# Second pipeline of a four-layer graph network: VectorE's scaling moved to the head of its step, half of the output scaling moved from ScalarE to GpSimd

**Trace summary.** One profiled execution on the slowest core, in us unless ns is written; L12 is line 12 of the kernel. 1 busy time (PEld: TensorE's weight loads), 2 busy tenths in 40 slices (PEclk: granted clock), 3 DMA queues, 4 the chain that ended last, 5 costly groups with the idle time before them and its releaser, 6 DMA issues. The chain is left out here.

```text
span 2802.5 us, 46205 instructions
## 1 busy us (share of the span) xinstructions
PE 2262.2 (81%) x12335; PEld 1598.5 (57%) x12335; DVE 2135.2 (76%) x7999; ACT 1785.0 (64%) x3624; POOL 2109.2 (75%) x1659
## 2 busy tenths in 40 slices
PE   2999999999999999988971465666998889487874
PEld 1767667676666666766751454533666666344442
DVE  3777777777777777888863699957899999488886
ACT  2788887887777777544531477743788888433331
POOL 5899999989999998577782587758757773457775
PEclk9999999999999999999985688878999999787786
DMA  3434332222222211133337666625456664201110
GB/s 72 93 103 115 108 96 87 80 65 62 63 62 63 62 59 51 35 40 40 45 39 222 205 195 200 182 82 162 154 180 201 199 198 168 80 23 34 35 37 24
DMA packets 289688, 281.61 MB, mean 100 GB/s; under 512 B 52607, under 2 KB 201455, under 8 KB 289450
## 3 DMA queue, kind: packets, MB, share of 16 engines
q1 hardware_dynamic: 246249, 234.17, 27.2%
q0 software_dynamic: 43200, 44.70, 8.3%
HBM read 137.89 MB, written 142.34 MB: 100 GB/s over the span
## 5 line engine op out<-in xcount | busy, mean ns | idle before, releaser
L621 POOL TENSOR_TENSOR rn<-chv,mhalf 128x4 f32<-128x4 f32 (+2 forms) x368 | 738.7, 2017 | 289.5 <-DVE chv L1654 135.0
L874 PE MATMUL pm<-Wf,gT 128*128 128x128 f32 x3936 | 459.5, 275 | 0.0
L874 PEld LDWEIGHTS pm<-Wf,gT 128*128 128x128 f32 x3936 | 451.3, 192 | 12.9 <-issue 12.9
L842 PE MATMUL pm3a<-w_n,Wf 128*128 128x512 f32 x492 | 264.2, 619 | 21.7 <-ACT gT L1048 21.4
L1127 ACT ACTIVATE w_n<-pT,cols 128x512 f32<-128x512 f32 x123 | 95.6, 777 | 245.1 <-PE pT L807 245.1
L842 PE MATMUL pm3b<-w_n,Wf 128*128 128x512 f32 x492 | 251.2, 592 | 0.0
L807 PE MATMUL pT<-ident,w_xh 128*128 128x128 f32 x1032 | 167.2, 286 | 97.7 <-DVE w_xh L1390 46.5
L807 PEld LDWEIGHTS pT<-ident,w_xh 128*128 128x128 f32 x1032 | 119.2, 143 | 180.2 <-DVE w_xh L1390 73.3
L1048 ACT ACTIVATE gT<-pm3a,bf1c 128x512 f32<-128x512 f32 x246 | 167.3, 680 | 52.3 <-PE pm3a L842 52.3
L1052 ACT ACTIVATE oB<-ub,ynm 128x128 f32<-128x128 f32 x392 | 181.2, 489 | 0.0
L1384 DVE SCALAR_TENSOR_TENSOR rn<-chs,rn 128x4 f32<-128x4 f32 x127 | 22.3, 176 | 201.4 <-POOL rn L621 201.4
(11 more groups left out here) (340 smaller groups left out, 6330.5 us busy)
## 6 DMA issues: line engine op xcount, KB each, us to landing
table_y<-oB SPq DMA_DIRECT2D x97, 256.0 KB, 2.0
xin<-in_x_dram SPq DMA_DIRECT2D x66, 256.0 KB, 2.7
table_c<-oA SPq DMA_DIRECT2D x65, 256.0 KB, 2.0
out_dram<-s2b SPq DMA_DIRECT2D x65, 256.0 KB
table_y<-X SPq DMA_DIRECT2D x51, 256.0 KB, 4.0
gT<-table_y SPq DMA_DIRECT2D x38, 256.0 KB, 4.2
xin<-table_b SPq DMA_DIRECT2D x34, 256.0 KB, 3.3
table_b<-s2b SPq DMA_DIRECT2D x33, 256.0 KB
```

Of the source, the lines that this page charges most:

```text
L621: return POOL.tensor_tensor(out, in_, mhalf[:, 0:in_.shape[-1]], ALU.pow)
L842: pe.matmul(pm3[c % 2][:], Wf1[:, c * P:(c + 1) * P], f(w["n2"][:]), start=True, stop=True).then_inc(mm3_done, 1)
L874: mm = pe.matmul(pm4[:, r * D:(r + 1) * D], gT[:, c, r * P:(r + 1) * P], Wf2[:, c, :], start=(c == 0 and r == 0), stop=(c == 3), skip_grou ...
```

**Starting point.**

| what | value |
|---|---|
| time, median of 3 | 2803.38 us (2800.11 to 2809.32) |
| profiled execution: its own time, its span | 2804.76 us, 2802.5 us |
| PE busy in the span | 2262.2 us (81%) |
| DVE busy | 2135.2 us (76%) |
| POOL busy | 2109.2 us (75%) |
| ACT busy | 1785.0 us (64%) |

**Task.**

```python
# third layer, from the batch normalisation on
h = relu((h - mean) * rsqrt(var + BN_EPS) * gamma + beta)
x = layernorm(x + (x + relu(h @ W2.T + b2)))
# fourth layer: agg is zero for a node without incoming edges
agg = segment_sum(alpha[:, None] * v[src], dst)
x = layernorm(x + (agg + x @ Wskip + bskip))
```

**Change tried.** VectorE's step now begins with the scaling of group s-6, and the sums and statistics follow in their old order. GpSimd scales tiles 2 and 3 of each output group, with a new semaphore `c_out_pool`; ScalarE scales tiles 0 and 1. The store, the reuse of `z5` and the reuse of the factors wait for both. In GpSimd's step the tiles stand after the root and before the gathers. Before the pipeline, the semaphore `c_skip` is merged into `c_ready`, which now counts to 3.

```diff
@@ SyncE
                     sp.wait_ge(c_out, n + 1)
+                    sp.wait_ge(c_out_pool, n + 1)
                     store_rows(sp, a["out"], Group(n // 2, n % 2, "N"), o3[n % 3]).then_inc(c_ost[n % 3], 16)
@@ GpSimd
                     pool.wait_ge(c_var, 5 * (i + 1))
                     ge(pool, c_xc, min(2 * i - 2, K2))
                     ge(pool, c_out, min(2 * i - 8 - EG, NG))
+                    ge(pool, c_out_pool, min(2 * i - 8 - EG, NG))
                     inverse_root(rn[:, i % 2, 0, :], vv[:]).then_inc(c_pow, 1)
+                if q.out is not None:
+                    k, n = q.out, q.out - EG
+                    pool.wait_ge(c_nm, k // 2 + 4)
+                    ge(pool, c_ost[n % 3], 16 * (n // 3))
+                    b, at0 = (k // 2 + 1) % 2, 8 + R * (k % 2)
+                    for r in (2, 3):
+                        last = POOL.tensor_scalar(o3[n % 3][:, r, :], z5[n % 5][:, r, :], rn[:, b, 0, at0 + r:at0 + r + 1],
+                                                  rn[:, b, 1, at0 + r:at0 + r + 1], ALU.mult, ALU.add)
+                    last.then_inc(c_out_pool, 1)
                 for t in (2 * q.s, 2 * q.s + 1):
@@ TensorE and ScalarE
-            pe.wait_ge(c_ready, 1)
+            pe.wait_ge(c_ready, 3)
-            act.wait_ge(c_ready, 1)
+            act.wait_ge(c_ready, 3)
@@ ScalarE
-                    for r in range(R):
+                    for r in range(2):
                         last = A.activation(o3[n % 3][:, r, :], z5[n % 5][:, r, :], ACT.Identity,
@@ VectorE
+                if q.norm is not None:
+...
                 if q.sum is not None:
...
                 if q.skip is not None:
                     n = q.skip - EG
                     dve.wait_ge(c_mm3, n + 1)
                     ge(dve, c_out, n - 4)
+                    ge(dve, c_out_pool, n - 4)
                     V.tensor_tensor(z5[n % 5], pm4[:].rearrange("p (r d) -> p r d", r=R), bcast(bsr), ALU.add).then_inc(c_z, 1)
                 if q.sum is not None:
...
-                if q.norm is not None:
...
                 if q.skip is not None:
...
```

More of the change, by code:

```diff
@@ L433, in build @@
         c_z, c_st2, c_var, c_pow, c_nm, c_out = sem("c_z"), sem("c_st2"), sem("c_var"), sem("c_pow"), sem("c_nm"), sem("c_out")
-        c_est, own_got, c_ready, c_skip = sem("c_est"), sem("own_got"), sem("c_ready"), sem("c_skip")
+        c_out_pool = sem("c_out_pool")
+        c_est, own_got, c_ready = sem("c_est"), sem("own_got"), sem("c_ready")
         XST = [16 * len(range(k, NG, 3)) for k in range(3)]
@@ L1586, in _ @@
             dve.wait_ge(mid["mm"], mid.at("mm", EG))
-            V.tensor_scalar(W1T[:], W1T[:], one_e2, None, ALU.mult).then_inc(c_skip, 1)
-            V.tensor_tensor(Ws[:], Ws[:], ident[:], ALU.add).then_inc(c_skip, 1)
-            dve.wait_ge(c_skip, 2)
+            V.tensor_scalar(W1T[:], W1T[:], one_e2, None, ALU.mult).then_inc(c_ready, 1)
+            V.tensor_tensor(Ws[:], Ws[:], ident[:], ALU.add).then_inc(c_ready, 1)
+            dve.wait_ge(c_ready, 2)
             dve.wait_ge(bns["ready"], BN_DONE)
@@ L1596, in step2 @@
                     V.tensor_scalar(newd_edge[:], newd_i[:], float(-N), 0.0, ALU.add, ALU.max).then_inc(setup_dve, 1)
[L1597 to L1613, removed]
                 if q.norm is not None:
@@ L1628, in step2 @@
                     last.then_inc(c_xc, 1)
+                if q.sum is not None:
+                    k = q.sum
+                    rows = X[:, k * R:k * R + R, :] if k < EG else xin6[(k - EG) % 6]
+                    dve.wait_ge(c_back, k + 1)
+                    ge(dve, c_xc, k - 3)
+                    V.scalar_tensor_tensor(out=y2[k % 4], in0=rows, scalar=2.0, in1=pT2[:].rearrange("p (r d) -> p r d", r=R),
+                                           op0=ALU.mult, op1=ALU.add).then_inc(c_y, 1)
+                if q.skip is not None:
+                    n = q.skip - EG
+                    dve.wait_ge(c_mm3, n + 1)
+                    ge(dve, c_out, n - 4)
+                    ge(dve, c_out_pool, n - 4)
+                    V.tensor_tensor(z5[n % 5], pm4[:].rearrange("p (r d) -> p r d", r=R), bcast(bsr), ALU.add).then_inc(c_z, 1)
+                if q.sum is not None:
+                    k = q.sum
+                    dve.wait_ge(c_y, k + 1)
+                    at0 = R * (k % 2)
+                    rows_stats(st[:, k // 2 % 2, at0:at0 + R, :], lambda r: y2[k % 4][:, r, :], c_st1)
                 if q.skip is not None:
```

**Estimate beforehand.** A ring from batch through root and GpSimd's tiles to z bounds each pair: 3.07 + 0.75 + (8.4 - 1.7) = 10.5 us, 1.4 more. Over 45 pairs +62 us, drain +3: 2868 us, range 2848 to 2888.

**After the run.** Change in run time: +3.1%.

The changed kernel takes 2890.86 us, median of four runs (2888.60 to 2894.91), against 2803.43 us: ratio 1.031, 95% interval 1.029 to 1.033. It is 87 us slower. The profiled execution took 2894.91 us, its span 2892.8 us, 90 us more than the span before.

A forecast was written before the change was run, and what follows sets the result against it.

The forecast's parts named there:

- the ring: Second pipeline: batch, GpSimd's root, its two tiles, then VectorE's next z back to the batch; 10.5 us a pair.
- the rest of the ring: VectorE's work from z to the end of the next batch: 8.4 - 1.7 us a pair, allowing 0.1 of overlap.
- VectorE's scaling at the head of the step takes TensorE's wait out of the ring, down to about 8.4 us a pair: Second pipeline: TensorE's transposes stop waiting for the scaling; alone this could cut a pair from 9.13 to 8.4 us.
- Only the scaling and y (the third layer's sum) fit into the time of root and tiles: VectorE, while z waits for GpSimd: only the odd step's scaling (1.10 us) and y (0.68 us) can run.
- Two tiles with start and semaphore cost 0.75 us: GpSimd behind the root: two output tiles estimated at 0.75 us, from a one-input pass of 0.292 us.
- GpSimd's gathers fit into the longer pair: GpSimd's step: it waited 1.2 us a pair; the longer pair has 2.6 us for 1.2 us of tiles.
- The drain adds 3 us: End of the second pipeline, which goes by roots: some 3 us more.
- The pair before takes 9.13 us: Second pipeline of the unchanged kernel: pairs of steps of 9.13 us, 45 of them in 408 us.
- the extra: Second pipeline's steady rhythm: each pair 1.4 us longer than before, +62 us over 45 pairs.
- The other side, 2770 us if z never waits for the tiles: GpSimd's tiles come early enough; VectorE's 8.4 us sets the pair, 33 us less; faster by over 0.3%: 6%.

**Why the prediction was right in its mechanism and too low in its size.**

The forecast was 2868 us, 2848 to 2888; measured were 2890.86. The direction, the mechanism and its place were right, the time lies 3 us outside the range. What failed is the size of two terms of the ring: GpSimd's two tiles with hand-over, put at 0.75 us, measured 1.03, and the rest of the ring, put at 6.7 us, measured 7.10 in pairs with gathers.

**The main cause.** GpSimd's output tiles stand behind its root, and the root waits for VectorE's last work of the even step, the batch. VectorE's fourth-layer sum (z) of the next step waits for those tiles because it reuses the buffer that they read. That ring sets the pair of steps: 11.03 us on average for 9.22, over 44 pairs 79.7 us of the 90 in the profiled executions. It is shown by moving only the tiles ahead of the root: 2810.06 us instead of 2890.86, with the same instructions on every engine. Load alone is not the cause: where GpSimd idled 6.08 us a pair, the pair was still 10.76 us.

**VectorE's scaling at the head of the step takes TensorE's wait out of the ring, down to about 8.4 us a pair.** This held, though the scaling stood fourth in the old step (after y, z and the statistics of y), not third. With VectorE's order alone, and all four output tiles on ScalarE, the kernel took 2757.91 us, ratio 0.983 (0.981 to 0.985), with pairs of 8.28 us and VectorE 99% busy. The change holds a gain of 45 us and buries it: the tiles cost 133 us on top of that kernel.

**Only the scaling and y (the third layer's sum) fit into the time of root and tiles.** This held. In the pair that begins at 2117 us the two were done 1.7 us after the batch, and VectorE then waited 2.46 us. With the tiles but the old order, where only y fits, one run took 3009.39 us.

**Two tiles with start and semaphore cost 0.75 us.** This is the first mis-sized term. It came from a one-input fill-and-select pass of 292 ns on the same shape; the scaling with two per-partition factors takes 0.44 us, and from the root's end to z's start pass 1.03 us. That is 0.28 us a pair, about 12 us over 44 pairs.

**The rest of the ring is VectorE's 8.4 less 1.7 us.** 6.7 us was exact for pairs without gathers: from z's start at 2388.97 to the end of the batch at 2395.68. With gathers it was 7.10 us. There GpSimd's tiles of the odd step come behind two gathers and begin while VectorE's bias instruction runs, which then takes 0.54 us instead of 0.16. This is the second mis-sized term, 0.4 us in some 31 pairs, about 12 us. With one gather in the even and three in the odd step, the tiles end earlier, the instruction takes 0.21 us, and the kernel took 2883.34 us, 7.5 us less. The prediction weighed GpSimd's gathers only as GpSimd's own load and not as something that moves its tiles onto a VectorE instruction.

The Trainium skill, "GPSIMD Engine Reference", section 1 (Specifications), says that GpSimd's interfaces to SBUF are shared with VectorE and that VectorE instructions with two SBUF inputs contend there. The trace agrees in part: the instruction that stretched (155 to 542 ns on average) reads two tensors in SBUF, and with the tiles moved ahead of the root it was the batch's first two-input subtraction that stretched, from 169 to 464 ns. But these stretches of about threefold came only where a gather ended and the tiles began before the instruction was through; in that same kernel a tile that was already running left the bias instruction at 157 to 270 ns. Why the beginning costs more is not shown.

**GpSimd's gathers fit into the longer pair.** As load they did: GpSimd still waited 1.24 us for the batch. But its four tiles, put at 1.2 us there, took 1.96 us (0.88 and 1.08), and 1.2 does not agree with the 0.75 us for two in the ring's own sum.

**The drain adds 3 us.** 5.9 us were measured for the last four batches.

**The pair before takes 9.13 us.** It averages 9.22 over the 44 pairs, which makes the forecast of the extra about 4 us too high. With the two mis-sized terms (12 and 12 us), the drain (3) and 44 pairs instead of 45, this accounts for the 23 us between 2868 and 2890.86 to within 2 us. That the time missed the range by only 3 us is in part luck, as this error went the other way.

**The other side, 2770 us if z never waits for the tiles.** The tiles ahead of the root give nearly such a kernel, but it took 2810 and not 2770 us: GpSimd's own work fills 9.79 us of every pair with gathers. That price left out this limit; only without the tiles did the kernel get below 2770 us (2757.91).

**What to carry to other kernels.**

When work moves to another engine, look at what stands before it in that engine's order and at who reuses its buffers: two tiles of 0.44 us behind a root that waits for VectorE's last instruction made every pair of steps 1.8 us longer. Add up the closed ring of waits first and the load of each engine second; an idle engine (6.08 us of 10.76 here) is no proof that work put on it is free. And test the two halves of a change alone: here one half gained 1.7% and the other turned it into a loss of 3.1%.

**What the hardware showed beyond what was expected.**

- A GpSimd scaling with per-partition factor and offset, 128 x 128 in f32, takes 437 ns at least and 443 ns in the median, and up to 637 ns beside VectorE's scaling. The same tile takes 482 ns in the median on ScalarE, and four of them 1.10 us on VectorE.
- Short VectorE instructions with two SBUF inputs stretched about threefold when GpSimd's tiles began behind a gather while they ran (155 to 542 ns and 169 to 464 ns). VectorE's scaling of four tiles, with one SBUF tensor, took 1.11 us with GpSimd's tiles already running beside it, for 1.10 before. It is not free of this either: with the old order and GpSimd's tiles beginning beside it, it took 1.14 us.
- TensorE's clock became part of the ring when TensorE idled in it. In the kernel with the tiles and the old order, after 3.61 us of waiting, four transposes took 1.12 us for 0.66 at a granted clock of 0.50 (1.2 GHz) instead of 1.00. The average pair took 13.6 us where 12.4 had been worked out. In the changed kernel the granted clock dipped too, to 0.95 of 2.4 GHz between 2100 and 2200 us, but TensorE was 80% busy there and no wait of VectorE for it shows.
